# A two-image attention and patch-matching kernel: zeros on TensorE in its waits, output weights written into place, variance about a pivot, own patches added in the matching stage

## What was changed

- Output weights: the stack layouts of the value weights (`wv_u` wider, `wv_c` new) are made in the preparation, so TensorE writes the folded weights for each of the four row combinations in the order of the stacks (seven or eight matmuls each in place of three or four). ScalarE and VectorE copy them from PSUM into `wfa`, `wfb`, `wfc`; the DMAs of the weights are gone, and the first unit of the output begins as soon as the first quarter is there.
- Zeros: matmuls by zeros are put where TensorE waits: 12 before the q and k units, 4, 15 and 13 between the steps of the softmax, 10 before the transposes of `motif_grams`.
- Statistics of the new x: the deviations are taken about a pivot (a mean over the first rows done), most of the partial sums during the output units, with only the last 16 rows behind the last unit; two reductions by ones follow in one accumulation. The last unit's sum and difference move from GpSimd to VectorE. The first piece of 12 columns is normalised and split in halves of 6, its low part on VectorE in place of GpSimd.
- Second image: x is no longer stored by the attention stage. `motif_grams` normalises its pieces earlier (every third unit), and from unit 17 on computes the normalised image times `std` plus own-patch weight, plus the mean, 8 rows at a time (16 times two VectorE instructions), and stores that to `x1_dram` in 8 parts; the own patches of `motif_terms` and their waits are gone.

```diff
...
+            def lay_out(i, w):
+
+                at = k["wv_u"][:, 3 * i:3 * i + 3, :]
+                nc.gpsimd.tensor_copy(at[:, :, 0:C], w[:, :, 0:C])
+                nc.gpsimd.tensor_copy(at[:, :, C:WV], w[:, :, 0:WV - C])
+                nc.gpsimd.tensor_copy(k["wv_c"][:, i, 0:C].rearrange("p (d o) -> p d o", d=3), w[:, :, 64:C])
+                nc.gpsimd.tensor_copy(k["wv_c"][:, i, C:C + 3], w[:, :, C])
+                nc.gpsimd.tensor_copy(k["wv_c"][:, i, C + 3:XCR], w[:, :, C])
...
-        WF_SCALE = (WSCALE, 0.5 * WSCALE, 0.5 * WSCALE, WSCALE)
-        wf_bank = lambda i: (ps_w[:, i, :] if i < 2 else ps[1][:, i - 2, :])
-        wf_at = lambda i: wf_bank(i)[0:CV, 0:3 * C].rearrange("p (t o) -> p t o", o=C)
-        by_dx = lambda t, lines, dx: t[lines].rearrange("p (a b) o -> p a b o", b=3)[:, :, dx, :]
+        wide = (ps[1][:, 0, :], ps[1][:, 1, :], ps_w[:, 0, :], ps_w[:, 1, :])
+        rest = (ps[0][:, 0, :], ps[0][:, 1, :], ps_g[:, :], ps_f[:, :])
+        taps_of = lambda bank: bank[:, 0:3 * C].rearrange("p (t o) -> p t o", o=C)
+        tail_of = lambda bank: bank[:, 3 * C:4 * C]
+        PARTS = ((3, 32, 0, 32), (2, 32, 2, 32), (0, 32, 4, 32), (1, 16, 6, 16), (1, 16, 8, 16))
...
-            sp.wait_ge(att_act, 7)
-            sp.dma_start(wfa[0:C], wf_hi[0:C]).then_inc(wf_in, 16)
-            sp.dma_start(wfa[C:P], wf_hi[0:32]).then_inc(wf_in, 16)
-            sp.dma_start(wfb[C:P], wf_hi[32:64]).then_inc(wf_in, 16)
-            for dx in range(3):
-                sp.dma_start(wfc[32 * dx:32 * dx + 32], by_dx(wf_hi, slice(64, C), dx)).then_inc(wfc_in, 16)
...
-                if m % 8 == 7:
+                if m % 8 == 7 and b == 0:
...
-                dve.wait_ge(att_act, 4 + i)
-                nc.vector.scalar_tensor_tensor(wf_lo[:, 3 * i:3 * i + 3, :], wf_at(i), WF_SCALE[i],
-                                               wf_hi[:, 3 * i:3 * i + 3, :], ALU.mult, ALU.subtract
-                                               ).then_inc(wf_split, 1)
+                taps = slice(3 * i, 3 * i + 3)
+                dve.wait_ge(att_act, 3 + 3 * i + 1)
+                nc.vector.tensor_tensor(wfb[0:C, taps, :], taps_of(wide[i])[0:C], wfa[0:C, taps, :], ALU.subtract
+                                        ).then_inc(wf_split, 1)
+                dve.wait_ge(att_act, 3 + 3 * i + 3)
+                nc.vector.scalar_tensor_tensor(wfc[C:XCR, i, :], wfc[C:XCR, i, :], k["minus_low"][C:XCR, 0:1],
+                                               tail_of(rest[i])[C:XCR], ALU.mult, ALU.add).then_inc(wf_split, 1)
...
+            def part_sums(j, parts=1):
+
+                e, rows = PARTS[j][2:]
+                of, slots = slice(e, e + 2 * parts), k["stats"][:, :, j:j + parts, :]
+                each = lambda v: slots.rearrange("p g q (e s) -> p g (q e) s", s=3)[:, :, :, v]
+                about = k["pivot"][:, :].unsqueeze(2).to_broadcast([P, GN, 2 * parts])
+                c.then_wait(nc.vector.tensor_tensor(dev_w[:, 0, :, of], each(1), about, ALU.subtract))
+                c.then_wait(nc.vector.tensor_tensor(dev_w[:, 1, :, of], dev_w[:, 0, :, of], dev_w[:, 0, :, of],
+                                                    ALU.mult))
+                if rows == QROWS:
+                    nc.vector.tensor_scalar(dev_w[:, 0, :, of], dev_w[:, 0, :, of], 2.0, None, ALU.mult)
+                c.then_wait(nc.vector.scalar_tensor_tensor(dev_w[:, 1, :, of], dev_w[:, 1, :, of],
+                                                           float(rows * GC // 2), each(2), ALU.mult, ALU.add))
...
+                share(n, 8, 8, 0)
+                share(n, 16, 6, 1)
+                share(n, 24, 5, 2)
+                share(n, 28, 4, 3)
...
-            for j, i in ((NQ - 2, PER - 1),) + tuple((NQ - 1, i) for i in range(PER)):
-                q = CHUNKS[j]
-                dve.wait_ge(evac, (j + 1) * PER)
-                last = chunk_stats(nc, img, q * QROWS, k["stats"], q, range(GN // PER * i, GN // PER * (i + 1)))
-            c.then_wait(last)
+            dve.wait_ge(evac, UNITS)
+            c.then_wait(part_stats(4, range(GN)))
+            part_sums(3, 2)
+            c.then_wait(nc.vector.tensor_reduce(k["sums"][:, 1], dev_w[:, :, :, 6:10], X, ALU.add))
...
-                nc.scalar.activation(wf_hi[:, 3 * i:3 * i + 3, :], wf_at(i), ACT.Copy, scale=WF_SCALE[i]
-                                     ).then_inc(att_act, 1)
-            act.wait_ge(wf_split, 4)
-            act.dma_start(wfb[0:C], wf_lo[0:C]).then_inc(wfl_in, 16)
-            for t, at in ((wf_hi, C), (wf_lo, C + 3)):
-                for dx in range(3):
-                    act.dma_start(wfc[at + dx:at + dx + 1], by_dx(t, slice(C, CV), dx)).then_inc(wfo_in, 16)
+                nc.scalar.activation(wfa[:, taps, :], taps_of(wide[i]), ACT.Copy).then_inc(att_act, 1)
+                nc.scalar.activation(wfb[C:P, taps, :], taps_of(rest[i])[C:P], ACT.Copy).then_inc(att_act, 1)
+                nc.scalar.activation(wfc[:, i, :], tail_of(rest[i])[0:XCR], ACT.Copy).then_inc(att_act, 1)
...
+            def add_zeros(bank, n):
+                for _ in range(n):
+                    nc.tensor.matmul(bank[:, 0:2 * C2], k["zeros"][:, 0:P], k["zeros"][:, 0:2 * C2], start=True, stop=True)
...
+            for _ in range(12):
+                nc.tensor.matmul(ps_g[0:C, 0:2 * C2], k["zeros"][:, 0:C], k["zeros"][:, 0:2 * C2], start=False,
+                                 stop=False, skip_group_check=True)
...
+            add_zeros(ps_w[:, 1, :], 4)
...
+            add_zeros(ps_w[:, 1, :], 15)
...
+            add_zeros(ps_w[:, 1, :], 13)
...
+                    for bank, first in ((wide[i], 0), (rest[i], 32)):
+                        nc.tensor.matmul(bank[:, C * dx:C * dx + C], k["wv_u"][:, 3 * i + dx, first:first + P], mix[:, :],
+                                         start=True, stop=True)
+                centre = i in (1, 2)
+                if centre:
+                    nc.tensor.matmul(tail_of(rest[i])[0:XCR], k["last_row"][:, i - 1, :], k["b_out"][:, :], start=True,
+                                     stop=False)
+                nc.tensor.matmul(tail_of(rest[i])[0:XCR], k["wv_c"][:, i, :], mix[:, :], start=not centre, stop=True
+                                 ).then_inc(att_pe, 1)
...
-            pe.wait_ge(wf_in, 16 * 3)
-            pe.wait_ge(wfl_in, 16)
-            for j in range(2):
-                conv(at(0, j), ORDER[0], slot_out[0], j, wfa, wfb, wfc, stacks=(0, 1), opened=True)
-            pe.wait_ge(wfc_in, 16 * 3)
-            pe.wait_ge(wfo_in, 16 * 6)
-            for j in range(2):
-                conv(at(0, j), ORDER[0], slot_out[0], j, wfa, wfb, wfc, stacks=(2,), opened=True)
-            for j in range(2):
-                last = nc.tensor.matmul(ps[0][:, j, 0:4 * C], k["zeros"][:, 0:P], k["zeros"][:, 0:4 * C], start=False,
-                                        stop=True, skip_group_check=True)
...
+        NORM_EVERY = 6 if b == 0 else 3
+        SUM_FIRST = UNITS - 2 * (H // SUM_ROWS) + 1
...
-            sp.wait_ge(normed, PIECES)
+            sp.wait_ge(normed, PIECES + 1)
             for q in range(NQ):
                 rows = slice(QROWS * q, QROWS * q + QROWS)
                 sp.dma_start(f_dram[:, QROWS * C * q:QROWS * C * (q + 1)],
                              img[:, rows, :].rearrange("p a c -> p (a c)")).then_inc(f_out, 16)
+            if b > 0:
+                for q in range(H // SUM_PART):
+                    sp.wait_ge(sum_done, (q + 1) * (SUM_PART // SUM_ROWS))
+                    sp.dma_start(x1_dram[:, SUM_PART * C * q:SUM_PART * C * (q + 1)],
+                                 x_sum[:, q % 2].rearrange("p a c -> p (a c)")).then_inc(sum_out[q % 2], 16)
+                for done in sum_out:
+                    sp.wait_ge(done, 16 * (H // SUM_PART // 2))
...
+            for _ in range(10):
+                nc.tensor.matmul(acc[3][:, 0:4 * CW], k["zeros"][:, 0:P], k["zeros"][:, 0:4 * CW], start=False,
+                                 stop=False, skip_group_check=True)
...
-            group_stats(nc, dve, c, k["stats"], k["dev"], part, sums(), mom, ready, summed, rooted)
+            dve.sem_inc(ready, 1)
+            dve.wait_ge(summed, 1)
+            per = 1.0 / (H * GC)
+            c.then_wait(nc.vector.tensor_scalar(part[:, 0, :], sums()[:, 0, :], 24.0 * per, None, ALU.mult))
+            c.then_wait(nc.vector.tensor_tensor(part[:, 2, :], part[:, 0, :], part[:, 0, :], ALU.mult))
+            c.then_wait(nc.vector.scalar_tensor_tensor(part[:, 1, :], sums()[:, 1, :], per, part[:, 2, :], ALU.mult,
+                                                       ALU.subtract))
+            dve.sem_inc(ready, 1)
+            nc.vector.tensor_tensor(mom[:, 0, :], part[:, 0, :], k["pivot"][:, :], ALU.add)
+            dve.wait_ge(rooted, 1)
+            if b > 0:
+                c.then_wait(nc.vector.tensor_copy(std[:, :], mom[:, 1, :]))
```

(121 more changed lines are left out.)

181 lines of the change are left out of this document (104 added, 77 removed).

## The program it belongs to

```python
x = x + attention(groupnorm(x))    # x: (2, 128, 128, 96) float32, 32 groups of 3 channels
x = x + patches(groupnorm(x))

def attention(x):                  # 1x1 conv, depthwise 3x3, channel attention in 4 heads
    q, k, v = split(conv3x3_depthwise(conv1x1(x) + b_qkv) + b_dw)
    attn = softmax((q / |q|) @ (k / |k|)^T * temperature)
    return conv1x1(attn @ v) + b_out

def patches(feature):              # (B, C, H, W) = (2, 128, 128, 96); 16 groups of 8 planes
    motif = the nine 3x3 shifts of every plane
    gram = einsum('bgjcl,bgjdl->bgjcd', motif, motif)
    # nearest other plane by d2 from gram -> u_max, c_max for each group and shift
    term = floor(motif * motif_nn * c_max / 8)
    out_ser = motif * (b != 0) + term          # own patches only in the second image
    return the nine shifts added back into place, out_ser
```

## Where the time went without the edit

| what | value |
|---|---|
| time, median of 3 | 1603.32 us (1598.54 to 1603.71) |
| profiled execution | 1601.62 us, span 1599.9 us |
| granted TensorE clock, mean | 0.92 |
| PE / PEld / DVE / ACT / POOL busy | 82% / 67% / 71% / 53% / 41% |
| DMA | 222.00 MB, 139 GB/s on the mean |
| DVE, L1457 (own patches, second image) | 16.28 us in 36 instructions |
| store of the normalised image, `f_planes<-img` | 8 of 1536.0 KB, median 14.0 us to landing |

### Its profile

How to read it: one execution, slowest core, us unless ns; L and a number is a source line. 1 busy time by engine, 2 the same in 40 slices (tenths; PEclk the granted TensorE clock), 3 DMA queues, 4 the chain that set the end, 5 groups by cost and what they waited for, 6 DMA issues and landing times. The chain is left out here.

```text
span 1599.9 us, 33510 instructions
## 1 busy us (share of the span) xinstructions
PE 1314.7 (82%) x13401; PEld 1067.6 (67%) x13401; DVE 1133.5 (71%) x1815; ACT 851.7 (53%) x915; POOL 655.1 (41%) x643
## 2 busy tenths in 40 slices
PE   0799997984987699999768868978849967898988
PEld 0699996984887355555457768968849954454554
DVE  8577775456863699999845555753664328999998
ACT  0455653112541698898544444531125517988876
POOL 2689991453220333230055666824542212433400
PEclk9999997997998799999968998988979988999999
DMA  6366631882141746352145555317910317353521
GB/s 220 85 206 205 198 89 34 246 249 80 41 176 64 257 123 213 109 168 69 64 129 170 159 178 178 101 36 217 275 56 2 160 65 247 98 187 111 163 66 55
DMA packets 82175, 222.00 MB, mean 139 GB/s; under 512 B 16913, under 2 KB 21107, under 8 KB 78851
## 3 DMA queue, kind: packets, MB, share of 16 engines
q1 hardware_dynamic: 69540, 179.14, 35.1%
q0 software_dynamic: 4992, 27.50, 5.4%
q10 hardware_dynamic: 7488, 13.24, 3.0%
HBM read 101.98 MB, written 67.04 MB: 106 GB/s over the span
## 5 line engine op out<-in xcount | busy, mean ns | idle before, releaser
L1505 PE MATMUL acc<-rnd,ident 128*128 128x376 f32 x1152 | 402.9, 494 | 25.4 <-ACT rnd L1488 25.4
L1505 PEld LDWEIGHTS acc<-rnd,ident 128*128 128x128 f32 x1152 | 222.3, 197 | 151.5 <-ACT rnd L1488 26.8
L809 PE MATMUL ps_a<-wa,xa 128*128 128x192 f16 x1536 | 309.5, 254 | 15.5 <-DVE y_s L599 11.7
L809 PE MATMUL ps_a<-wb,xb 128*128 128x192 f16 x1536 | 308.3, 253 | 0.0
L1483 ACT ACTIVATE rnd_m<-prod,plus_round,scale 128x1504 f32<-128x1504 f32 x144 | 235.8, 1637 | 83.2 <-DVE prod L1324 73.9
L1324 DVE TENSOR_TENSOR prod<-fc,near 128x1504 f32<-128x1504 f32 x144 | 246.9, 1715 | 24.1 <-DMA near<-f_planes,index 17.4
L533 POOL TENSOR_TENSOR vt<-z 96x256 f32<-96x256 f32 x248 | 253.8, 1044 | 18.7 <-ACT z L710 18.5
L1432 DVE SCALAR_TENSOR_TENSOR over<-prod,scale,rnd 128x1504 bf16<-128x1504 f32 x144 | 255.4, 1775 | 2.6 <-PE acc L1509 2.6
L1386 POOL DMA_INDIRECT near<-f_planes,index x56 | 143.6, 2565 | 248.6 <-DVE prod L1324 241.8
L1488 ACT ACTIVATE rnd<-rnd_m,minus_round 128x1504 f32<-128x1504 f32 x144 | 223.2, 1550 | 28.3 <-PE acc L1509 22.5
L809 PE MATMUL ps_a<-wfa,xa 128*128 128x96 f16 x1536 | 159.4, 208 | 16.3 <-DMA wfb<-qk 8.5
(11 more groups left out here) (256 smaller groups left out, 2268.3 us busy)
## 6 DMA issues: line engine op xcount, KB each, us to landing
xb<-xa ACTq DMA_DIRECT2D x64, 195.0 KB, 2.7
x_planes<-img SPq DMA_DIRECT2D x8, 1536.0 KB, 6.5
f_planes<-img SPq DMA_DIRECT2D x8, 1536.0 KB, 14.0
fc<-f_planes SPq DMA_DIRECT2D x16, 768.0 KB, 6.7
x1c<-x_planes SPq DMA_DIRECT2D x16, 768.0 KB, 5.6
out<-x1c SPq DMA_DIRECT2D x16, 768.0 KB, 3.9
v_a<-xa SPq DMA_DIRECT2D x40, 260.0 KB, 2.7
v_b<-xb SPq DMA_DIRECT2D x40, 260.0 KB, 3.2
```

Source lines behind the costliest of these rows:

```text
L809: mm = lambda a, w, first, end: nc.tensor.matmul(out(i), a, w, start=first and not opened, stop=end and not opened, skip_group_check=opened)
L1505: nc.tensor.matmul(o(m), k["ident"][:, :], rnd[:, n % RNDS, BR * m:BR * m + BR, :], start=False, stop=False, skip_group_check=True)
```

## On the chip

New time over old: 0.9847, so faster.

The changed kernel takes 1578.22 us (median of 4 runs, 1575.06 to 1583.93); the kernel before took 1601.99 us beside it (4 runs, 1598.54 to 1603.71). The ratio is 0.9847, 95% interval 0.9816 to 0.9877, so about 24 us less. The profiled execution took 1579.51 us with a span of 1577.8 us; the mean granted clock of TensorE is 0.933.

What follows compares the result with a forecast made beforehand. The prediction took chains between stages as the bound, and VectorE in the second image's third stage. Its terms summed as 1603 - 9 - 17 - 11 + 5 = 1571 us, range 1557 to 1586 us.

Steps and rivals of the forecast that it cites:

- the four terms: Output weights 9 us less, statistics to first transposes 17 less, own patches 11 less, second image's added VectorE work 5 more.
- the removal of the own patches from the third stage: Second image's third stage: own patches are its difference from the first image, 275.3 against 263.9 us, so 11 us less.
- That the stores of x stall VectorE behind the normalised image: Second image, second stage: from x's third part VectorE waits for a buffer behind 6 MB; TensorE loses about 5 us.
- Output weights, 9 us forecast: Softmax end to first output use: without DMAs the first unit follows the last copied quarter, 4 to 5 us less each image.
- Statistics and first piece, 17 us forecast: Last 36 statistics to first transposes: 21.0 us becomes about 12.5, 8.5 us less for each image.
- That the zeros lie in waits: Zero matmuls between stages sit in waits; their gain in clock is within the other terms, with no term of its own.
- a way to 1610 us: Rival: x stores stall VectorE and TensorE at every part, over 35 us, and zeros delay following steps; chance of slower 0.03.

Runs made afterwards that it cites:

- the execution of 1614.68 us: Profiled execution of the changed kernel with the own patches put back into the third stage; longest of ten, left out of that kernel's 1592.14 us median.

## Looking back

### Why the prediction came near, and which of its terms were off

The prediction was 1571 us, the time 1578.2. The direction and the largest mechanism were right; the forecast gain of 32 us was a third larger than the 24 us measured. By the stretches of the two traces, the four terms forecast at 9, 17 and 11 us less and 5 us more gave 6.0, 6.3 and 11.2 less and 1.3 more. So the statistics brought 10.7 us less than forecast and the weights 3.0 less, and the stores cost 3.7 less than forecast, which made good a part of it.

**The main cause of the result is the removal of the own patches from the third stage.** There VectorE set the pace of the second image: it was busy 269.5 of 275.3 us, and with the own patches gone 254.3 of 264.1 us. So the stage fell by 11.2 us, to the length it has in the first image. The prediction said 11 us for it. With this part alone moved the kernel took 1587.71 us against 1601.01, ratio 0.9914 (0.988 to 0.9948), 14 us less. In the changed kernel with it alone put back, the time was 1592.14 us against 1606.17, ratio 0.9913 (0.9876 to 0.9951), which is 11 us above the changed kernel's 0.9847. The first figure is uncertain by 5 us and the second by 6 or more, so the two agree. In the trace of the kernel with this part alone, 4.2 us of the gain lie in the first image, where this part does nothing.

**That the stores of x stall VectorE behind the normalised image: wrong in size.** The prediction added 5 us for it, and put the new work of VectorE at some 28 us. In the changed trace the sums of x take VectorE 35.9 us, and it waits once for a free buffer, 1.6 us, at the third part, where the prediction had the waits begin. From the first low half to the indices the second image takes 1.3 us more than before (115.86 for 114.52). VectorE had room: between the first and the last low half it was busy 35 of 85 us before and 67 of 85 after, and TensorE, which sets the pace there, was busy 84.8 us before and 84.7 after. The stores of the normalised image were issued 26 us behind the first low half in place of 54, as the pieces are normalised every third unit, and 11 us ahead of the first store of x. The moved own patches cost something else that the prediction did not see: 3.5 us at the head of the second stage, told under the statistics below and counted there.

**Output weights, 9 us forecast: 6 measured, and for another reason.** The prediction held that the missing DMAs bring it, and gave the zeros no term of their own. It read 17.9 us for the way from the softmax to the first output sum, from the start of the last softmax row; from its end it is 17.5 us. From the end of the softmax to the first output sum, in us, first and second image:

| kernel | zeros | weights | image 1, clock | image 2, clock |
|---|---|---|---|---|
| before | no | DMA | 17.5, 0.50 | 17.4, 0.50 |
| zeros taken out of the changed one | no | direct | 18.4, 0.55 | 19.3, 0.52 |
| DMAs put back in the changed one | yes | DMA | 13.6, 0.88 | 14.9, 0.78 |
| changed | yes | direct | 11.7, 1.00 | 17.2, 0.60 |

A granted clock of 0.50 is 1.2 GHz, 1.00 is 2.4 GHz; values between are means over the stretch. Direct writes alone lose 1 to 2 us, as TensorE does twice the matmuls of the fold at 1.2 GHz; the zeros alone win 2.6 and 3.9; both together win 5.8 when 2.4 GHz are held, and 0.3 when not (17.18 for 17.44). That the 6 us came near the 9 is luck: the part that the prediction credited brings nothing by itself. Without the zeros TensorE ran 13 us of matmuls without a gap at 0.50 in each image before the first float16 matmul of the output.

In the second image of the changed kernel the clock fell to 0.50 at 1072.6 us, in the middle of matmuls that had run without a gap for 2 us, behind idle gaps of 0.4 and 0.3 us that the first image has too; it stayed there for 13.7 us. Of the eight such stretches in the four kernels with both zeros and direct writes, six took 11.7 us and two 17.2, one of them in the execution of 1614.68 us. In those two the clock had been at 0.50 until 2.7 and 2.3 us into the softmax, in the six others at most until 1.4 us. The Trainium skill, TensorE: Matmul & The Clock Gate, section "What's actually happening", has two states of the clock, set by how busy the engine has been recently, at a phase that the kernel doesn't choose. The two levels agree with these rows, but the 13 us above, busy without a gap and at 0.50 throughout, are more than recent work alone accounts for; why two stretches of eight fell isn't shown by them.

In total the kernel without the zeros took 1583.43 us, ratio 0.9868, and the one with the DMAs 1573.61 us, ratio 0.982; neither stands clear of the changed kernel's 0.9847. The parts are shown by their stretches, not by the whole time.

**Statistics and first piece, 17 us forecast: this is the step that failed most.** Up to the first transposes it was right: 21.0 us became 12.1 and 11.9, that is 18 us in all. What failed is the step from there to the time, that a sooner first transpose is a shorter stage. Two things, ahead of that stretch and behind it, take most of it back:

- The work moved from behind the last output unit into the units ahead of it fills VectorE there. A unit takes 2.42 us, in which VectorE had 0.7 us to spare; two of the last take 3.15 and 3.68, 2.0 us lost in each image, the same in all five kernels with the new statistics and in none with the old.
- The first transposes are of little use until VectorE copies their low half out, and that it does only when it has normalised two more pieces. Before, the low half followed 1.5 us behind the first transpose; now 3.3 us and, in the second image, 7.2 us.

So up to the first low half the gain is 7.0 us in the first image and 3.3 in the second, less 2.0 each: 6.3 us of the 17. With the old statistics and first piece put back the kernel took 1580.48 us, ratio 0.9866 (0.9816 to 0.9915), 3 us more by the ratio; that interval allows for the 6.3 us and for none as well, so the 6.3 rest on the stretches.

The second image's 7.2 us have a cause of their own, and it was tested. Two small instructions (0.7 us) that make the gains for the summed x stood ahead of the third piece. They pushed its normalisation into GpSimd's subtraction of the second piece (1182.60 to 1185.89), and four instructions that take 1.7 us took 4.58. With the two put behind the sixth unit the way from the reciprocal to the first low half was 7.3 us in place of 10.8. By the Trainium skill, SBUF — State Buffer, section "Who interferes with whom", VectorE, in the modes in which it uses two ports and which `tensor_scalar` can enter, and GpSimd share a pair of ports, which one instruction holds to its end while the other blocks fully. The trace agrees: VectorE's last one of the four ends at 1186.1, 0.2 us behind GpSimd's.

**That the zeros lie in waits: wrong in one place.** The prediction gave them no cost, though it named as a way to 1610 us that they might delay the steps behind them. The twelve ahead of the q and k units do lie in a wait in the first image, 4.0 us for a transfer, and there the first q and k sum comes 16.6 us behind the deviation, in place of 18.8 before. In the second image the loads of x hold TensorE's transposes until the inputs of the first unit are ready, so the twelve stand in front of it for 3.8 us, and the sum comes 2.3 us later than before (23.8 for 21.5). Without the zeros it is 21.6 us; the five traces with them have 22.7 to 24.7 us there, the three without 20.4 to 21.6.

**What was left out.** The q and k units of the second image take another 2.4 us (246.48 for 244.04) in the changed trace. Their transposes wait for the loads of x (50.0 us in all with those ahead of the units, 48.1 before), and over seven traces, that of 1614.68 us left out, the units vary between 243.3 and 250.1 us with no relation to what was changed. The output units vary as well: 77.6 to 88.2 us. No cause for single traces is claimed; this spread is as large as each of the smaller parts.

### What to carry to other kernels

- Work taken off the engine that paces a stage pays, but not always in full: VectorE had 15.1 us less to do in the third stage, which got 11.2 us shorter. The sister stage without that work gives the bound (264 us here). Its new place costs little if another engine sets the pace there: with this part alone moved, some 36 us of new work made the second stage 2.0 us longer, where VectorE had been busy 35 us of 85.
- Moving work from behind a loop into its last rounds is only free as far as each round has room: compare what each single round gets with what it has left over (0.7 us here), not the mean. And follow the chain beyond the first instruction that starts earlier, to the first result that is taken away from it.
- A direct way that replaces a transfer by twice the matmuls is worth it only with the clock it will really get. Look at the granted clock of that stretch first, and test clock and way apart.
- Zeros put in a wait are free only while the wait is there. The same twelve matmuls gained 1.5 us in one image and cost about 2 us in the other, against the kernel without them, as the second had no wait at that place.

### What the runs showed of the hardware

- TensorE can fall from 2.4 to 1.2 GHz while it is busy: a mean granted clock of 0.60 over 17.2 us with 16.78 us busy. It happened in two stretches of eight with the same instructions in them.
- A busy TensorE does not always rise, either: without the zeros it ran the fold's float32 matmuls for 13 us without a gap at a granted clock of 0.50, in both images.
- With 32 matmuls by zeros between the steps of the softmax the next stretch had a granted clock of 0.60 to 1.00, without them 0.50 to 0.55.
- VectorE's in-place `tensor_scalar` in float32 and GpSimd's subtraction hold each other up: 4 instructions that take 1.7 us alone took 4.58 us beside one of GpSimd of 3.29 us.
